# A fused macaron network on one core: the router inside the scan stage handles two sequences per pass

### What is the reference?

```python
x = x + _L1_attn_ref(_layernorm(x), ...)        # the scan
x = x + 0.5 * _L1_ffn_ref(_layernorm(x), ...)   # the routed experts

def step(h, inp):                               # in _L1_attn_ref: 256 channels, 16 states
    dlt_t, B_t, C_t, x_t = inp
    dA = jnp.exp(dlt_t[:, :, None] * A)
    h = h * dA + dlt_t[:, :, None] * B_t[:, None, :] * x_t[:, :, None]
    y_t = jnp.einsum('bdn,bn->bd', h, C_t)
    return (h, y_t)

def _L1_ffn_ref(x, gate_w, w1, b1, w2, b2, gamma, beta):
    residual = x
    mu = jnp.mean(x, axis=-1, keepdims=True)
    var = jnp.mean(jnp.square(x - mu), axis=-1, keepdims=True)
    xn = (x - mu) * jax.lax.rsqrt(var + LN_EPS) * gamma + beta
    probs = jax.nn.softmax(jnp.einsum('bld,de->ble', xn, gate_w), axis=-1)
    w, idx = jax.lax.top_k(probs, TOP_K)
    w = w / jnp.sum(w, axis=-1, keepdims=True)
    ...
    return output + residual
```

### Which lines change?

The scan stage's router now runs over a list of groups: sequences 0 to 11 in six pairs, and 12 to 15 alone, so there are ten passes instead of sixteen. `due` is the group whose last sequence was s-1, and `placing` the one whose last sequence was s-2; where there is none the router does nothing at that point. A pair has eight tiles. VectorE's operations take all eight at once. The PSUM area for turned rows holds four tiles, so ScalarE and TensorE turn the rows in halves (the second half at n = 11), and the gate's products follow at n = 12 and not at 11. VectorE's `dve_2a`, `dve_2b` and `dve_2c` begin one state later. ScalarE's `act_2` (the exponential) now stands behind `to_hT` of the next normalized rows. The sixteen scatters of a pair follow the states 8 to 15 of one sequence and 0 to 7 of the next, one each. `pe_2` needs 44 small matmuls for eight tiles, where it needed 14 for four.

```diff
         act.wait_ge(self.flipped, self.half(s, h))
-        nc.scalar.activation(self.xnT[:, h * SEQ:(h + 1) * SEQ], psT[:, 0:SEQ], ACT.Copy).then_inc(self.turned, 1)
+        if self.first:
+            nc.scalar.activation(self.xnT[:, h * SEQ:(h + 1) * SEQ], psT[:, 0:SEQ], ACT.Copy).then_inc(self.turned, 1)
+        else:
+            nc.scalar.activation(self.xnT[:, h * SEQ:(h + 1) * SEQ], psT[:, 0:SEQ], ACT.Identity, scale=self.k.gamma[:, :], bias=self.k.beta[:, :]).then_inc(self.turned, 1)
 
...
 
-    def act_back(self, nc, act, s):
+    def act_back(self, nc, act, s, tiles=None):
         n = self.norm
         t0, T = self.cut(s)
-        for j in range(T):
+        for j in tiles or range(T):
             x = rows_of(self.k.X, t0 + j)
...
         G, N = Take(st, k, source), Norm(st, k, "n")
-        R = Router(st, k, False, lambda b: psR[:, :], lambda b: psR[:, 0:4 * EXPERTS], lambda b: psR[:, 256:])
+        pairs = [[s, s + 1] for s in range(0, BATCH - 4, 2)] + [[s] for s in range(BATCH - 4, BATCH)]
+        R = Router(st, k, False, None, lambda b: psR[:, 0:2 * ST * EXPERTS], lambda b: psR[:, 256:], [len(one) * ST for one in pairs], ring=True)
+        ended = lambda s: sum(one[-1] <= s for one in pairs)
+        ends = {one[-1]: g for g, one in enumerate(pairs)}
+        END = len(pairs) - 1
         linked, setup, closed, normed, flipped, turned, fronted, emptied, z_fronted, z_done, silu_done, mixes, mixed = map(
...
                     pe.wait_ge(G.taken, s + 1)
-                    at_least(pe, R.centred, s - 2)
+                    at_least(pe, R.centred, ended(s - 3))
                 if g >= 2 and s > 0:
...
                         at_least(pe, added, s - 1)
-                        at_least(pe, R.counted, s - 2)
+                        at_least(pe, R.counted, ended(s - 3))
                     nc.tensor.matmul(out[:, :], mixer[:, 0, :], pre[:, dt, :], start=True, stop=False)
...
 
-            def logits(s):
-                pe.wait_ge(added, s + 1)
-                pe.wait_ge(mixed, min(s + 3, BATCH) * DT)
-                at_least(pe, R.rowed, s)
-                R.pe_1a(nc, pe, s, s % 2)
-
-            def places(s):
+            def turn_rows(s, g, h):
+
+                if h == 0:
+                    pe.wait_ge(added, s + 1)
+                    pe.wait_ge(mixed, min(s + 3, BATCH) * DT)
+                    at_least(pe, R.rowed, g)
+                else:
+                    pe.wait_ge(R.turned, R.half(g, 0))
+                R.pe_flip_half(nc, pe, g, g % 2, h, psR)
+
+            def logits(g):
+                pe.wait_ge(R.turned, R.half(g, len(pairs[g]) - 1))
+                for h in range(len(pairs[g])):
+                    R.pe_logits_half(nc, pe, g, g % 2, h)
+
+            def places(s, g):
                 pe.wait_ge(added, min(s + 2, LAST))
-                R.pe_2(nc, pe, s, s % 2)
...
                         total(s - 1, 1 - b, NB - 2)
@@ -1543,8 +1560,8 @@
                         out(s - 1)
                     if n == 3 and after:
                         conv(s + 1, 3, psA[:, :])
-                    if n == 4 and older:
-                        places(s - 2)
+                    if n == 5 and placing is not None:
+                        places(s - 2, placing)
                     if n in (4, 5) and after:
...
                         steps(s + 1, 0)
-                    if n == (10 if after else 8) and before:
-                        logits(s - 1)
+                    if n == (10 if after else 8) and due is not None:
+                        turn_rows(s - 1, due, 0)
                     if n == 10 and after:
                         steps(s + 1, 1)
-                    if n == (11 if after else 9) and before:
-                        R.pe_1b(nc, pe, s - 1, 1 - b)
+                    if n == 11 and due is not None and len(pairs[due]) > 1:
+                        turn_rows(s - 1, due, 1)
+                    if n == (12 if after else 9) and due is not None:
+                        logits(due)
                     if n == 12 and later:
...
             out(LAST, psA)
-            places(LAST - 1)
+            places(LAST - 1, END - 1)
             pe.wait_ge(h_ready, BATCH * NB)
             keep_busy(psX[:, 0, :], 6)
-            logits(LAST)
+            turn_rows(LAST, END, 0)
             keep_busy(psX[:, 0, :], 1, SEQ // 2)
-            R.pe_1b(nc, pe, LAST, 1)
-            R.pe_2(nc, pe, LAST, 1)
+            logits(END)
+            R.pe_2(nc, pe, END, END % 2)
 
...
                         decay(s + 1, 1 - b, n + 3 - NB)
-                    if n == 1 and older:
-                        R.act_back(nc, act, s - 2)
+                    if n == 1 and placing is not None:
+                        R.act_back(nc, act, placing, range(ST))
+                    if n == 3 and placing is not None and len(pairs[placing]) > 1:
+                        R.act_back(nc, act, placing, range(ST, 2 * ST))
                     if n == 2 and after:
...
                         silu(s + 1, 1 - b, (psA[:, :], psA[:, :]))
-                    if n == (6 if after else 5) and before:
-                        R.norm.act_root(nc, act, s - 1)
+                    if n == (6 if after else 5) and due is not None:
+                        R.norm.act_root(nc, act, due)
                     if n == 6 and later:
                         normal(s + 2)
                     if n == 7 and after:
                         to_xc(s + 1, 1 - b)
                     if n == 8 and after:
                         to_low(s + 1)
-                    if n == (9 if after else 7) and before:
-                        R.act_rows(nc, act, s - 1, 1 - b, (s - 1) // 2)
+                    if n == (9 if after else 7) and due is not None:
+                        R.act_rows_half(nc, act, due, due % 2, 0)
                     if n == 10 and after:
                         size(s + 1, 0)
-                    if n == (10 if after else 8) and before:
-                        R.act_1(nc, act, s - 1, 1 - b)
+                    if n == (10 if after else 8) and due is not None:
+                        R.act_turn_half(nc, act, due, 0, psR)
                     if n == 10 and after:
                         size(s + 1, 1)
                         soften(s + 1)
+                    if n == 11 and due is not None and len(pairs[due]) > 1:
+                        R.act_rows_half(nc, act, due, due % 2, 1)
+                        R.act_turn_half(nc, act, due, 1, psR)
                     if n == 12 and after:
                         lengthen(s + 1)
-                    if n == (12 if after else 10) and before:
-                        R.act_2(nc, act, s - 1)
                     if n == 12 and later:
                         to_hT(s + 2)
+                    if n == (12 if after else 10) and due is not None:
+                        R.act_2(nc, act, due)
+                    if n == 12 and later:
                         empty(s + 2, 0, psA[:, :])
                     if n == 13 and later:
                         empty(s + 2, 1, psR[:, :])
-            R.act_back(nc, act, LAST - 1)
-            R.norm.act_root(nc, act, LAST)
-            R.act_0(nc, act, LAST, 1, LAST // 2)
-            R.act_1(nc, act, LAST, 1)
-            R.act_2(nc, act, LAST)
+            R.act_back(nc, act, END - 1)
+            R.norm.act_root(nc, act, END)
+            R.act_rows_half(nc, act, END, END % 2, 0)
+            R.act_back(nc, act, END)
+            R.act_turn_half(nc, act, END, 0, psR)
+            R.act_2(nc, act, END)
 
...
                     nc.gpsimd.tensor_tensor(HC[:, n % RP, :, :], H[:, n % RH, :, :], BC[:, n // CHUNK % SLOTS, 1, n % CHUNK:n % CHUNK + 1, :].to_broadcast([P, DT, SEQ]), ALU.mult).then_inc(hc_ready, 1)
-                    if n >= 8 and there(s - 2):
-                        R.pool_one(pool, s - 2, s % 2, n - 8)
-            R.pool_one(pool, LAST - 2, 1, 7)
-            R.pool(pool, LAST - 1, 0)
-            R.pool(pool, LAST, 1)
+                    if n >= 8 and s - 2 in ends:
+                        R.pool_one(pool, ends[s - 2], ends[s - 2] % 2, n - 8)
+                    if n < 8 and s - 3 in ends and len(pairs[ends[s - 3]]) > 1:
+                        R.pool_one(pool, ends[s - 3], ends[s - 3] % 2, n + 8)
+            R.pool_one(pool, END - 2, END % 2, 7)
+            R.pool(pool, END - 1, 1 - END % 2)
+            R.pool(pool, END, END % 2)
 
...
                         add(s - 1)
-                        small.begin(R.norm.dve_stats(nc, chain, s - 1))
+                    if n == 3 and due is not None:
+                        small.begin(R.norm.dve_stats(nc, chain, due))
                     if n == 4 and later:
                         small.begin(normalize(s + 2))
-                    if n == 5 and older:
-                        small.begin(R.dve_2c(nc, dve, chain, s - 2, b))
-                    if n == (7 if after else 5) and before:
```

(40 more changed lines are left out.)

### What does the profiler show before the change?

The page is one execution under the profiler, slowest core; times in us unless marked ns, Lnnn a source line. Parts: engine busy times, 40 slices in busy tenths (PEclk is TensorE's granted clock), DMA queues, the critical chain, the costliest instruction groups (busy, mean ns, idle before and its releaser), DMA issues. The chain is left out here.

```text
span 3322.2 us, 49074 instructions
## 1 busy us (share of the span) xinstructions
PE 2522.7 (76%) x12952; PEld 1774.5 (53%) x12952; DVE 2071.3 (62%) x6083; ACT 1569.2 (47%) x3093; POOL 1697.9 (51%) x1349
## 2 busy tenths in 40 slices
PE   3329996766299964449997888888888898769991
PEld 3318885655288853338883333343333343348891
DVE  5234445653444444334444999999999999954443
ACT  3105544653145533225454665656665656425551
POOL 4644441244444425644441567666766666644451
PEclk9999998988599986569998999999999999879996
DMA  9127773110177742147762444434444333336776
GB/s 308 44 90 215 212 211 99 41 55 31 43 216 214 212 128 90 55 144 215 215 194 89 136 142 136 129 128 140 140 140 129 129 128 134 123 101 211 214 214 174
DMA packets 268819, 479.26 MB, mean 144 GB/s; under 512 B 37453, under 2 KB 181803, under 8 KB 268560
## 3 DMA queue, kind: packets, MB, share of 16 engines
q1 hardware_dynamic: 225280, 405.41, 40.7%
q0 software_dynamic: 34816, 68.00, 5.7%
q10 hardware_dynamic: 8592, 4.33, 0.4%
HBM read 383.22 MB, written 98.54 MB: 145 GB/s over the span
## 5 line engine op out<-in xcount | busy, mean ns | idle before, releaser
L1736 POOL TENSOR_TENSOR ssm_HC<-ssm_H,ssm_BC 128x1024 f32<-128x1024 f32 x255 | 599.9, 2353 | 412.8 <-DVE ssm_psX L1806 341.5
L1492 PE MATMUL ssm_psY<-ssm_HC,ident 128*128 128x512 f32 x1020 | 522.3, 637 | 113.2 <-POOL ssm_HC L1736 113.2
L1650 ACT ACTIVATE ssm_dA<-ssm_delta,A 128x511 f32<-128x511 f32 x512 | 333.0, 710 | 187.2 <-DVE ssm_H L1815 117.9
L1492 PEld LDWEIGHTS ssm_psY<-ssm_HC,ident 128*128 128x128 f32 x1020 | 191.7, 198 | 381.8 <-issue 190.1
L1813 DVE TENSOR_TENSOR_SCAN ssm_H<-ssm_dA,ssm_psX 128x512 f32<-128x512 f32 x256 | 309.3, 1208 | 0.0
L1815 DVE TENSOR_TENSOR_SCAN ssm_H<-ssm_dA,ssm_psX 128x512 f32<-128x512 f32 x256 | 304.8, 1191 | 0.0
L471 POOL DMA_INDIRECT xslots<-att_r_xn,att_r_idx x128 | 128.0, 1000 | 247.2 <-DVE att_r_idx L451 208.3
L877 POOL DMA_INDIRECT a_back<-a_yr,a_to_row x144 | 139.8, 971 | 168.6 <-DVE a_yr L952 132.1
L877 POOL DMA_INDIRECT b_back<-b_yr,b_to_row x144 | 139.8, 971 | 167.0 <-DVE b_yr L952 128.5
L877 POOL DMA_INDIRECT d_back<-d_yr,d_to_row x144 | 139.8, 971 | 163.3 <-DVE d_yr L952 128.0
L877 POOL DMA_INDIRECT c_back<-c_yr,c_to_row x144 | 139.8, 971 | 158.1 <-DVE c_yr L952 123.1
(11 more groups left out here) (566 smaller groups left out, 5891.9 us busy)
## 6 DMA issues: line engine op xcount, KB each, us to landing
ssm_BC<-bc_rows SPq DMA_DIRECT2D x128, 1024.0 KB
a_W<-in_l_pack SPq DMA_DIRECT2D x72, 514.0 KB
b_W<-in_l_pack SPq DMA_DIRECT2D x72, 514.0 KB
c_W<-in_l_pack SPq DMA_DIRECT2D x72, 514.0 KB
d_W<-in_l_pack SPq DMA_DIRECT2D x72, 514.0 KB
a_xs<-xslots SPq DMA_DIRECT2D x72, 131.0 KB
b_xs<-xslots SPq DMA_DIRECT2D x72, 131.0 KB
c_xs<-xslots SPq DMA_DIRECT2D x72, 131.0 KB
```

What stands on the lines that cost most here:

```text
L1492: last = nc.tensor.matmul(psY[:, dt, :], k.ident[:, :], HC[:, n % RP, dt, :], start=(n == 0), stop=(n == NB - 1))
L1650: last = nc.scalar.activation(dA[:, n % RA, dt, 1:], delta[:, b, dt, 1:], ACT.Exp, scale=A[:, dt, n:n + 1])
L1736: nc.gpsimd.tensor_tensor(HC[:, n % RP, :, :], H[:, n % RH, :, :], BC[:, n // CHUNK % SLOTS, 1, n % CHUNK:n % CHUNK + 1, :].to_broadcast([ ...
```

### How fast was the old version?

| | |
|---|---|
| Time, median of 3 runs | 3317.47 us (3313.06 to 3324.73) |
| Profiled execution: its own time, and its span | 3323.99 us, 3322.2 us |
| Mean granted TensorE clock, share of full speed | 0.909 |
| Busy share of the span: PE, DVE, ACT, POOL | 76%, 62%, 47%, 51% |
| First and last scan operation of the scan stage (start) | 1803.4 us, 2920.7 us |
| POOL product H times C, 255 times | 599.9 us, 2353 ns each |
| DVE scan, two halves, 256 times each | 309.3 us at 1208 ns, 304.8 us at 1191 ns |
| POOL scatters of this router, 128 times | 160.1 us, 1251 ns each |

### Faster or slower?

Run time stayed within half a per cent, up by 0.48%.

The changed kernel took 3335.23 us (median of 14 runs, 3324.76 to 3342.99). The kernel before took 3317.60 us in the runs beside them (14 runs, 3307.89 to 3326.36). The ratio is 1.0048, 95% interval 1.0035 to 1.0061: slower by 0.5%, where 0.5% faster was forecast.

What follows compares the result with a forecast made beforehand. VectorE was taken to bound the scan stage: six passes fewer save 21 us, wider operations in six pairs cost 5 us, so 16 us come off and the rest hides. Forecast 3302 us, range 3292 to 3312 us.

Steps and rivals of the forecast that it cites:

- VectorE bounds the stage, and a small operation costs its distance to the next start: Scan stage: VectorE busy 99.10 of 100 us; router operations cost 0.07 to 0.09 us each by start distance; 16 us saved.
- The rest should hide: Scan stage, other engines: ScalarE's second half of rows (1.64 us plus turn), TensorE's extra matmuls and spread scatters add no time.
- 16 extra small matmuls per pair: TensorE in each pair's router pass: the added small matmuls fall into its waits for GpSimd, at no cost.
- The adverse case: At n = 11 ScalarE's second half and turn wait delay VectorE's logarithm 3 to 4 us per pair: about 3322 us.

### Why was the prediction wrong?

**The main cause.** For each pair of sequences ScalarE makes the second half of the router's rows behind the softplus's exponential and the decay of state 14; TensorE, which takes its work in order, stands idle 4.3 us before the turn of that half, falls to 1.2 GHz, and has the diagonal and sum of another state ahead of the gate's products. VectorE, which bounds the stage, asks for the products 5.75 us too early, six times: 34.5 us of new idle time against 15.0 us of saved work. The proof is the kernel in which ScalarE makes the second half of the rows before the softplus's exponential and all else stays as changed: 0.9931 of the time before (0.9907 to 0.9955) where the change measured 1.0048. The difference of the ratios, 0.0117, is 39 us of 3312: 34.3 us of the wait for the products and 5.6 us of a smaller one for TensorE, before the addition of a sequence's output to X.

The profiles of the kernel before and after give the whole account: 15.0 us of work saved, 34.5 us of waits for the products and 4.4 us for a buffer of the scatters added, and 6.3 us of smaller waits gone (before the addition to X, before the gate and for the exponential's result), which is 17.6 us more. The medians differ by 17.6 us too, the scan stage of the profiles by 16.6, so the sum is right to a few us and not to the tenth.

**VectorE bounds the stage, and a small operation costs its distance to the next start: right.** The forecast took six passes fewer, at wider operations, for 16 us less on VectorE's line, counted by the distance from one start to the next. VectorE's busy time fell by 15.0 us, 2071.3 to 2056.3. With the rows early, pairs were 13.7 us faster than the same order with single groups (3292.83 against 3306.54 us on one chip; single groups have no second half of rows to move). The term was right in size. What the forecast put at nothing is that the other moves of the change are worth something by themselves: with all groups single the kernel took 0.9977 of the time before, 6 us less. The changed kernel has this too; without it the loss would be larger.

**"The rest should hide", since ScalarE is one third idle and TensorE has waits for GpSimd: this step failed.** The forecast put the second half of the rows, with its turn, at no cost. It cost 34.5 us of idle time on VectorE. Shares of idle time say nothing on when an operation comes out of an in-order queue. The second half's chain (rows, turn, copy, products) is about 5 us of work, but it crosses three engines, and at each it stood behind work for something else: on ScalarE behind the softplus's exponential (2275.28 to 2277.43) and the decay of state 14, which starts at 2277.33; on TensorE behind the diagonal and sum. TensorE's waits for GpSimd took up little of it: they shrank from 113.8 to 104.4 us, while TensorE stood 27.4 us more before the turns of the rows, where it can't do the next sum. For the 16 extra small matmuls per pair the step held: VectorE waits for the places they make only in the tail, 2.5 us, as before (2.9). The Trainium skill says in "PSUM — Partial Sum Buffer", section "Engine vs sequencer instructions", that the queues of ScalarE, VectorE and GpSimd are strictly first in, first out, and that matmuls start and complete in program order. This case's trace agrees: the products' input was ready at 2282.24, and they started at 2286.65 behind 5.4 us of matmuls that had nothing to do with them.

**The adverse case named the wrong link.** It had ScalarE reach the softplus's logarithm too late, so that VectorE waits for it. With the change the logarithm ended at 2285.83, and VectorE used it at 2293.38, without a wait; taking off the 5.70 us of stall just before, it would by estimate have come to it at 2287.68, which is still later. The amount was too small as well: 5.75 us per pair and not 3 to 4, so that the time was 3335 us and not 3322. What waits in VectorE's program is the first operation of the choice, which is issued when it is begun, between two states, and not at a later step: it stops the scans.

**The clock was missing in the sum.** Before the idle 4.33 us the granted clock was 1.00 (2270 to 2276 us), behind it 0.50, and the diagonal's matmuls took 3.62 us, where the same work took 1.88 us in the kernel with the rows early. With five filling matmuls in the idle time the wait for the products fell from 34.5 to 19.5 us, and the ratio from 1.0048 to 0.9998 (0.9987 to 1.0009). The Trainium skill's page "TensorE: Matmul & The Clock Gate", section "Part 1: The HAM clock gate (the "warmup" mystery)", says that the array gets half its pulses after idling and all of them again after sustained work; the clock of 0.50 and back to 1.00 agrees.

**The other suspects.** With all groups of one sequence and every other move of the change kept, the kernel took 0.9977 of the time before (0.9961 to 0.9992), so the later starts and the new order together cost nothing. The 44 small matmuls of a pair's places and the spread scatters are still there in the kernel that measured 0.9931. The scatters do one small harm, which was read and not tried: once, where a pair is followed by single groups, VectorE waits 4.4 us to write rows whose buffer the last of sixteen scatters still reads. The kernel before has no such wait. The kernel with the rows early has it too (4.5 us), and is 0.7% faster in spite of it.

**What stays open.** With the products put right behind the second turn, the wait at them fell to 18.2 us but the ratio only to 1.0035 (1.0018 to 1.0052), and with the rows early as well it was 0.9998, worse than the 0.9931 without this move. Both kernels show 8.3 us of waiting before the scan. The timelines show for what: TensorE's later convolutions come late, ScalarE waits 3.24 us per pair to empty their PSUM area, and the decay that the scan needs stands behind that and ends some 0.1 us before the scan starts. GpSimd is not it: the scan only needs the product of four scans before, and that of two before had ended (2292.33 us, scan at 2295.24). In the kernel with both moves, how much of the lateness is TensorE's 3.20 us of standing before the products, and how much the 1.2 GHz at which it then ran them and the diagonal (3.58 and 3.63 us), no run separates. Nor does one show why the moves of the change bring 6 us with single groups.

### What carries over to other kernels?

When work is batched to save operations on the engine that bounds a stage, follow the batch's chain through every in-order queue that it crosses and write down when the last link comes out; compare that with the moment at which the bounding engine asks. An average share of idle time is no slack. A producer late by a few microseconds on an engine that is only 66% busy can cost the bounding engine more than the batch saves: here 34.5 us against 15.0. Put independent work between two links of such a chain, not ahead of the first one: the sum of another state cost nothing between the turn and the products, and made TensorE idle when it was moved behind them.

### What did the runs show of the hardware?

An idle stretch of TensorE of 3.2 us (before the products, both moves) or 4.3 us (as changed) was followed by a granted clock of 0.50 and matmuls at twice the time, 3.58 against 1.89 us, while stretches of 1.06 us were followed by full speed. The kernel before already has such falls: at the end of thirteen sequences TensorE waits 3.8 to 4.0 us for GpSimd, and the four matmuls behind take 0.61 to 0.94 us each on average, where four at full clock took 0.49. One of them:

```profile
2077.00:2081.00 4.00, 0.17 (x1) 0.00 (x0) 3.97 (x8) 4.00 (x8) 2.35 (x1) 0.89 0.05 19
2081.00:2084.80 3.80, 3.78 (x5) 1.71 (x6) 3.42 (x6) 3.49 (x8) 3.35 (x2) 0.50 0.73 232
```

VectorE waits 0.42 and 1.61 us there for what TensorE does at that clock. The length of the idle stretch alone does not decide: with the rows early, stretches of 2.4 us at the same place of six sequences were followed by 0.49 to 0.50 us a matmul four times and by 0.92 twice, and with all groups single one of 3.9 us was followed by 0.49.

Inside a chain that the bounding engine waits for, that fall cost 2.5 us per pair and 15 us in all, as much as the whole saving.

A float32 `matmul` call of 512 columns is two instructions of 0.43 us each here. Read as one of 0.47 us it led to filling matmuls for 7.03 us where 3.8 were meant.
